# The cosine product of q and k reads the PSUM bank of the QKV product instead of the copy in SBUF

### Which function is being tuned?

```python
def rotary_xpos(q, k):
    ...
    q = q * cos * scale + rotate_half(q) * sin * scale
    k = k * cos / scale + rotate_half(k) * sin / scale
    return (q, k)

def _layer(x, wqkv, qs, ksc, wo, lg, lb, w1, b1, w2, b2):
    b, n, _ = x.shape
    h = shift_token(x)
    qkv = h @ wqkv
    q, k, v = jnp.split(qkv, 3, axis=-1)
    ...
    q = l2norm(q) * qs
    k = l2norm(k) * ksc
    q, k = rotary_xpos(q, k)
    o = local_attention(q, k, v)
    o = o.transpose(0, 2, 1, 3).reshape(b, n, INNER)
    x = x + o @ wo
    ...
```

### What does the change do?

`rot_cos` takes its first operand from the PSUM bank of the product instead of from the SBUF slot `qs`. It still waits for `qkv_copy`. In the planner the bank is closed by `rot_cos` instead of `qkv_copy`, and the slot of `qs` by `rot_sin` alone. The start times were planned anew; nine entries of the table moved.

```diff
                 op("qkv_copy", *vj, on="act", us=0.975, after=[("qkv", *vj)],
-                   closes=[("QKV", *vj)])
+                   closes=[])
                 op("norms", *vj, on="dve", us=0.6, after=[("qkv_copy", *vj), ("rnorm_step", *before)], closes=[("QSQ", *vj)])
                 op("rot_sin", *vj, on="pool", us=1.5, after=[("qkv_copy", *vj)], opens=[("rot2", "ROT2", *vj)], closes=[("QS", *vj)])
-                op("rot_cos", *vj, on="dve", us=0.67, after=[("qkv_copy", *vj)], opens=[("rot1", "ROT1", *vj)], closes=[("QS", *vj)])
+                op("rot_cos", *vj, on="dve", us=0.67, after=[("qkv_copy", *vj)], opens=[("rot1", "ROT1", *vj)], closes=[("QKV", *vj)])
...
-                dve.tensor_tensor(rot1[:, slot("ROT1", b, l, j)], qs[:, slot("QS", b, l, j)],
+                dve.tensor_tensor(rot1[:, slot("ROT1", b, l, j)], bank("QKV", b, l, j).rearrange("p (h d) -> p h d", h=FH),
                                   rope[:, l, 2 * (j // 2), j % 2, :].unsqueeze(1).broadcast_to([P, FH, FD]),
                                   ALU.mult).then_inc(end("rot_cos", b, l, j), 1)
```

More of the change, by code:

```diff
@@ L347 @@
         (7,): 347.19, (8,): 347.98, (9,): 351.51, (10,): 357.26, (11,): 357.91, (12,): 360.15, (13,): 362.07,
-        (14,): 368.5, (15,): 369.67},
+        (14,): 368.45, (15,): 369.67},
     "pv": {(0,): 339.51, (1,): 341.46, (2,): 346.01, (3,): 349.32, (4,): 352.81, (5,): 357.67, (6,): 372.57,
@@ L364 @@
     "f_h": {(0,): 407.83, (1,): 456.65, (2,): 536.66},
-    "shift": {(0, 0): 408.85, (0, 1): 466.04, (1, 0): 469.91, (1, 1): 527.09},
+    "shift": {(0, 0): 408.72, (0, 1): 466.04, (1, 0): 469.91, (1, 1): 527.09},
     "qkv": {(0, 0): 405.71, (0, 1): 408.64, (0, 2): 412.56, (0, 3): 417.23, (0, 4): 420.55, (0, 5): 417.24,
@@ L369 @@
         (1, 0): 478.34, (1, 1): 478.66, (1, 2): 480.42, (1, 3): 482.93, (1, 4): 504.0, (1, 5): 496.77},
-    "norms": {(0, 0): 413.52, (0, 1): 418.48, (0, 2): 420.96, (0, 3): 421.46, (1, 0): 481.25, (1, 1): 482.26,
+    "norms": {(0, 0): 413.77, (0, 1): 418.48, (0, 2): 420.96, (0, 3): 421.46, (1, 0): 481.25, (1, 1): 482.26,
         (1, 2): 487.28, (1, 3): 487.51},
@@ L389 @@
         (1, 5): 507.16, (1, 6): 511.01, (1, 7): 516.1},
-    "ls_exp": {(0, 0): 431.37, (0, 1): 431.74, (0, 2): 432.76, (0, 3): 433.67, (0, 4): 440.07, (0, 5): 441.5,
+    "ls_exp": {(0, 0): 430.56, (0, 1): 431.74, (0, 2): 432.27, (0, 3): 433.67, (0, 4): 440.07, (0, 5): 441.5,
         (0, 6): 447.33, (0, 7): 450.05, (1, 0): 501.91, (1, 1): 501.93, (1, 2): 504.01, (1, 3): 507.44, (1, 4): 508.95,
         (1, 5): 508.99, (1, 6): 515.01, (1, 7): 516.44},
-    "ls_rec": {(0, 0): 431.89, (0, 1): 432.97, (0, 2): 435.47, (0, 3): 438.01, (0, 4): 440.38, (0, 5): 441.3,
-        (0, 6): 446.07, (0, 7): 450.21, (1, 0): 500.5, (1, 1): 502.69, (1, 2): 506.76, (1, 3): 509.1, (1, 4): 509.46,
+    "ls_rec": {(0, 0): 431.89, (0, 1): 432.97, (0, 2): 436.39, (0, 3): 438.01, (0, 4): 440.38, (0, 5): 441.3,
+        (0, 6): 446.07, (0, 7): 450.21, (1, 0): 500.5, (1, 1): 502.69, (1, 2): 506.76, (1, 3): 509.57, (1, 4): 509.46,
         (1, 5): 511.68, (1, 6): 518.22, (1, 7): 520.93},
@@ L401 @@
         (1, 5): 512.17, (1, 6): 516.23, (1, 7): 517.47},
-    "lt_copy": {(0, 0): 433.42, (0, 1): 438.04, (0, 2): 446.31, (0, 3): 443.85, (0, 4): 448.85, (0, 5): 448.91,
+    "lt_copy": {(0, 0): 433.42, (0, 1): 438.04, (0, 2): 446.31, (0, 3): 443.85, (0, 4): 448.85, (0, 5): 449.43,
         (0, 6): 450.75, (0, 7): 452.8, (1, 0): 504.78, (1, 1): 507.91, (1, 2): 510.91, (1, 3): 512.48, (1, 4): 516.09,
[1 row of a table removed]
[1 row of a table added]
     "lo": {(0, 0): 442.16, (0, 1): 445.08, (0, 2): 448.01, (0, 3): 454.78, (1, 0): 507.05, (1, 1): 511.12,
```

### What does the profiler show before the change?

The page is one execution under the profiler, slowest core; times in us unless marked ns, Lnnn a source line. Parts: engine busy times, 40 slices in busy tenths (PEclk is TensorE's granted clock), DMA queues, the critical chain, the costliest instruction groups (busy, mean ns, idle before and its releaser), DMA issues.

```text
span 3238.5 us, 62953 instructions
## 1 busy us (share of the span) xinstructions
PE 2633.5 (81%) x19213; PEld 1537.7 (47%) x19213; DVE 2300.1 (71%) x6133; ACT 2257.9 (70%) x5571; POOL 1230.1 (38%) x2060
## 2 busy tenths in 40 slices
PE   2688888888888888888888888888888888888876
PEld 2344455444454444445444545544445444545443
DVE  3667778766778877777877667877777876777753
ACT  0477776767777777777777777677777677777673
POOL 1243434343434343443434343334343434333331
PEclk7799999999999999999999999999999999999997
DMA  2111100111100111100011100011110011110000
GB/s 99 34 34 36 32 26 20 31 36 36 33 24 20 31 36 36 35 26 26 22 36 36 35 28 24 21 36 35 36 30 26 18 35 36 36 32 24 16 3 2
DMA packets 97417, 98.30 MB, mean 30 GB/s; under 512 B 7428, under 2 KB 83652, under 8 KB 96964
## 3 DMA queue, kind: packets, MB, share of 16 engines
q1 hardware_dynamic: 97092, 94.29, 9.4%
HBM read 59.62 MB, written 29.36 MB: 27 GB/s over the span
## 4 chain that ended last, share of the span: by engine, by line
PE 37%; DVE 23%; ACT 20%; issue 15%; POOL 3%; DMA 1%; SPq 1%; DVEq 0%; ACTq 0%; POOLq 0%
PE banks L1420 4%; DVE negm L1050 4%; PE banks L1436 4%; ACT PT L823 3%; DVE ss L1123 3%; PE banks L1459 3%; PE banks L1447 3%; PE banks L1410 3%; PE banks L1299 2%; PE banks L1412 2%; PE banks L1332 2%; PE banks L1319 2%; PE banks L1387 2%; PE banks L1470 2%; DVE rot L1144 2%
## 5 line engine op out<-in xcount | busy, mean ns | idle before, releaser
L729 POOL TENSOR_SCALAR Pr<-Pr,rsum 128x128 f32<-128x128 f32 (+1 forms) x1024 | 393.3, 399 | 1072.1 <-DVE rsum L1175 1070.3
L1050 DVE TENSOR_REDUCE negm<-banks 128x4 f32<-128x1024 f32 x512 | 619.8, 1217 | 55.3 <-PE banks L1299 49.1
L823 ACT ACTIVATE PT<-banks 128x1024 f32<-128x1024 f32 x512 | 513.6, 1028 | 130.0 <-PE banks L1319 128.4
L761 POOL TENSOR_TENSOR rot<-qs,rope 128x256 f32<-128x256 f32 x512 | 492.6, 996 | 94.5 <-ACT qs L854 91.8
L1387 PE MATMUL banks<-fqkv,sh 128*128 128x512 f32 x768 | 376.9, 614 | 6.4 <-POOL sh L750 6.3
L879 ACT ACTIVATE Pr<-Sm,nmx 128x128 f32<-128x128 f32 x512 | 203.7, 398 | 245.2 <-DVE nmx L1169 239.0
L748 POOL COPY sh<-yT 64x256 f32<-64x256 f32 x128 | 63.4, 495 | 720.0 <-DVE yT L1196 391.3
L1420 PE MATMUL banks<-con,Pr 128*128 128x128 f32 x1536 | 274.9, 288 | 41.5 <-POOL Pr L729 29.3
L1332 PE MATMUL banks<-PT,vaug 128*32 128x256 f32 x4096 | 278.6, 390 | 17.6 <-ACT PT L823 17.4
L1299 PE MATMUL banks<-KA,QA 56*128 56x256 bf16 x2048 | 215.1, 291 | 91.4 <-DMA KA<-scratch 29.2
L887 ACT ACTIVATE PTs<-banks 128x384 f32<-128x384 f32 x512 | 241.2, 485 | 41.7 <-PE banks L1420 40.3
(11 more groups left out here) (181 smaller groups left out, 5363.7 us busy)
## 6 DMA issues: line engine op xcount, KB each, us to landing
scratch<-parts SPq DMA_DIRECT2D x64, 384.0 KB, 2.8
QA<-scratch SPq DMA_DIRECT2D x128, 96.0 KB
KA<-scratch SPq DMA_DIRECT2D x128, 96.0 KB
QA<-scratch SPq DMA_DIRECT2D x128, 64.0 KB
KA<-scratch SPq DMA_DIRECT2D x128, 64.0 KB
xt<-x_dram SPq DMA_DIRECT2D x32, 128.0 KB, 2.8
QA<-scratch SPq DMA_DIRECT2D x128, 32.0 KB
KA<-scratch SPq DMA_DIRECT2D x128, 32.0 KB
```

Of the source, the lines that this page charges most:

```text
L729: ins = pool.tensor_scalar(v, v, rsum[:, s, t:t + 1], 1.0, ALU.mult, ALU.mult)
L761: ins = pool.tensor_tensor(r[:, :, hf * z:hf * z + hf], q[:, :, hf * (1 - z):hf * (1 - z) + hf], sn[:, :, hf * z:hf * z + hf].broadcast_to ...
L823: act.activation(PT[:, slot("P", b, p)], pair("ST", b, p), ACT.Exp).then_inc(end("st_exp", b, p), 1)
L1050: dve.tensor_reduce(negm[:, :, :, p], pair("S", b, p), AX.X, ALU.max, negate=True).then_inc(end("s_max", b, p), 1)
```

### How long did it take before?

| | |
|---|---|
| time, median of 3 | 3232.63 us (3232.3 to 3239.82) |
| the profiled execution's own time | 3240.58 us |
| its span in the profile | 3238.5 us |
| mean granted TensorE clock (share of full) | 0.947 |
| TensorE (PE) busy | 2633.5 us, 81% |
| VectorE (DVE) busy | 2300.1 us, 71% |
| ScalarE (ACT) busy | 2257.9 us, 70% |
| GpSimd (POOL) busy | 1230.1 us, 38% |

### What was predicted before the run?

VectorE was taken to set the pace where the change acts, no engine over the whole kernel; 11 to 14 us from VectorE, 3 us from GpSimd, less 3 us of bank waits, was summed as 12 us off: 3221 us, range 3193 to 3251.

### What happened to the run time?

The edit saved 1.6% of the run time.

The changed kernel takes 3185.27 us (median of 4 runs, 3179.49 to 3193.98) against 3236.23 us before (4 runs). The ratio is 0.9844, with a 95% interval of 0.9815 to 0.9873: 1.6% faster, about 50 us.

What follows compares the result with a forecast made beforehand.

Steps and rivals of the forecast that it cites:

- what the operand does to the cosine product: VectorE's 256 cosine products: with one operand in PSUM, 872 ns falls to about 680 ns each, 49 us of VectorE's work.
- share of the chain of waits: VectorE's 23% of the whole kernel's chain of waits, taken as the part of its 49 us that is gained: 11 us.
- the other side of the blocking: GpSimd's sine products, beside the cosine products, may get a little shorter too: counted as 3 us of gain.
- the bank: PSUM bank held 1.8 us longer, until the cosine product ends: counted as 3 us of new waits on TensorE.
- The way to a slower kernel: Longer bank hold delays TensorE's next product at each of 64 layer passes, 0.5 us each: 32 us lost, 3253 us.
- The order hardly moves, so nothing is added for it: Order of steps in the newly planned kernel: claimed almost unchanged, counted as no gain or loss.
- The sum: Whole kernel: all gains less new waits, 12 us off, giving 3221 us.

### Why was the prediction wrong?

**The main cause of the result** is the changed operand itself: VectorE and GpSimd no longer stretch each other in the cosine and sine products, VectorE has about 2.5 us less to do in every batch element, and since it is busy for 96% of the stretch in which that work lies, the element is 2.4 to 2.6 us shorter at the same TensorE clock. With plan and banks held the same and the operand alone moved from SBUF to the bank, the kernel went from 3257.0 to 3188.45 us. The kernel as changed took 3185.27 us against 3236.23 us.

**Right: what the operand does to the cosine product.** About 680 ns and 49 us less were forecast; 681 ns and 49.0 us were measured. Its slowest call went from 1283 to 693 ns. Before, only calls beside a sine product were stretched: 192 of them took 933 ns in the mean, the 64 others 694 ns at most. The excess of the slowest call, 1283 - 681 = 602 ns, is less than one sine product (711 ns at least), as if it had waited for one to end. By the Trainium skill ("SBUF — State Buffer", section "Who interferes with whom") a VectorE instruction with two SBUF inputs and a GpSimd instruction that reads SBUF share a read interface, and the one that comes second is blocked until the first is done. By that rule, the trace agrees, with 1.23 us before and 0.68 us after for the cosine product beside sine products, and with the first sum, which keeps both inputs in SBUF and is still at 898 ns instead of 684 ns.

**The step that failed: VectorE's saving was multiplied by its share of the chain of waits, 23%,** which made 11 us of 49 us. The share is taken over the whole kernel, and it is not steady either: it was 18% in the changed kernel with 3185.27 us and 23% in the one with the old table and the operand in the bank, with 3188.45 us. What counts is the stretch in which the work lies, from one rotation to the next: there VectorE was busy for 44.18 of 46.22 us, and it became 2.71 us shorter with 2.49 us less work for VectorE. An element of 94.23 us went to 91.62 us with the clock full in both. The proof by the way back: VectorE was given 600 ns more ahead of each of the four last products of the rotations in an element, where no sine product runs. The stretch up to the last of them then took 50.48 us at a granted clock of 0.97, as before the change (50.45 us at 0.97; 48.25 us at 0.96 in the changed kernel), although GpSimd kept its saving. That kernel took 3313.95 us, more than before the change, since its mean clock fell to 0.917. The forecast itself had said that VectorE works almost without idle time there, and then did not use it. This holds inside the stretch; at its start VectorE waits for ScalarE's copy, 113.8 us in all before the change.

**Mis-sized: the other side of the blocking.** GpSimd's shorter sine products were set at 3 us of the end, and VectorE's other instructions at nothing. GpSimd's sine products lost 101.7 us (996 to 797 ns), and other VectorE instructions beside GpSimd got shorter too: VectorE's busy time fell by 81.6 us, 32.6 us more than the cosine product explains. The largest of these is the first step of the norm's refinement, 384 to 192 ns, 12.2 us. GpSimd's length in itself matters little: with 390 ns more ahead of each pair of sine products, which gave back three quarters of GpSimd's saving in an element, the element at full clock took 0.7 us longer (92.32 us), and the kernel 3194.79 us, which is not clear of the changed kernel's interval.

**Mis-sized: the bank.** New waits were set at 3 us. With the longer hold and the assignment of banks that follows from it, the operand still in SBUF, the kernel took 3257.0 us, 0.6% or 20 us more than before. TensorE's QKV products waited 32.9 us for the cosine product there, and another wait of TensorE, for ScalarE's copy after the transposes, went from 8.6 to 44.2 us. In the changed kernel the two are 8.8 and 10.9 us. Which of the two made the 20 us was not separated; the kernel with the old table and the operand in the bank still has 41.8 us of the second and is as fast as the changed one, which speaks for the first. An element at full clock shows no cost (94.08 us against 94.23 us before), and the clock is not the reason: its mean over the runs is 0.950 in both kernels. The way to a slower kernel that the forecast named, 0.5 us at each of 64 layer passes, exists as 30 waits of 0.3 us in the changed kernel and was far smaller than the gain.

**Not in the forecast: the clock.** The gain at equal clock, estimated at 75 us from 2.4 us in 31 elements, came out as 50 us. More elements run with part of their time at TensorE's lower level (21 of 28 at a mean clock of 0.95 or less, 10 before), and TensorE's busy time for the same matmuls rose by 15.2 us. At 0.95 an element took 3.9 us longer than at full clock (95.49 and 91.62 us). This return is read from the traces; no run isolated it.

**"The order hardly moves, so nothing is added for it"** held: with the old table the kernel with the operand in the bank took 3188.45 us (0.9852 of before), with the new one 3185.27 us (0.9844).

The sum was 12 us for a measured 50 us. The direction held, the range (3193 to 3251 us) did not.

### What carries over to other kernels?

Where the engine that you shorten is busy for nearly all of the stretch in which the work lies (96% here), count its saving whole, and not by its share of the chain over the kernel; take the stretch's busy time per engine first. Where a VectorE instruction with two SBUF inputs is much slower in the mean than its minimum, look for GpSimd beside it: here one operand in PSUM freed both engines (872 to 681 ns and 996 to 797 ns), and a saving of 32.6 us on VectorE's other instructions came on top. If TensorE's clock moves, compare stretches at the same granted clock before adding up. If you hold a bank longer, expect that the planner's other assignment makes waits of its own.

### What did the runs show of the hardware that was not expected?

- The PSUM operand costs the 128 x 512 product nothing that shows: 668 ns at least from the bank, 670 ns at least from SBUF.
- The lower clock comes in portions. Elements of the same work took 91.6 us at full clock, 92.8 us at 0.98 and 95.5 us at 0.95 in the changed kernel. Two places of it, each with 1 us in which TensorE stood still and 6 us a little later:

```profile
1465.65:1466.65 1.00, 0.00 (x0) 0.00 (x0) 0.97 (x3) 0.98 (x3) 0.00 (x0) 1.00 0.00 0
1468.65:1474.65 6.00, 5.79 (x28) 3.76 (x26) 4.00 (x12) 2.79 (x10) 0.78 (x2) 0.50 0.01 3
1183.08:1184.08 1.00, 0.00 (x0) 0.00 (x0) 0.96 (x3) 0.98 (x3) 0.00 (x0) 1.00 0.00 0
1186.08:1192.08 6.00, 4.51 (x37) 2.67 (x33) 5.57 (x22) 3.68 (x15) 1.22 (x4) 1.00 0.00 0
```

  The same 1 us of standing still was followed by 6 us at half clock in one element and by none in another, with the same work before it. Which of the two comes was not settled here. With 2 us of standing still at that place, in the run with VectorE's length given back, the mean clock fell to 0.917. By the Trainium skill ("TensorE: Matmul & The Clock Gate", section "HAM oscillation — how this bites in real kernels") a wait for a DMA of about 3 to 5 us that comes back in each pass of a loop throttles TensorE anew in each pass. The waits here are for VectorE and shorter, 3.2 us at the longest, and all steady elements of that run were still at 0.91 or 0.93.
- A pad on VectorE need not lengthen it: 46.1 us of added instructions ahead of the cosine products raised its busy time by 11.0 us. The first sums, which came later and met fewer sine products, took 21.4 us less (115.0 to 93.6 us).
